# Every third weight block of the outer projections turned on TensorE, key rows made by a product, weights split three units ahead

**Profile.** The page is one execution under the profiler, slowest core; times in us unless marked ns, Lnnn a source line. Parts: engine busy times, 40 slices in busy tenths (PEclk is TensorE's granted clock), DMA queues, the critical chain, the costliest instruction groups (busy, mean ns, idle before and its releaser), DMA issues.

```text
span 554.2 us, 11741 instructions
## 1 busy us (share of the span) xinstructions
PE 496.8 (90%) x4272; PEld 362.5 (65%) x4272; DVE 381.0 (69%) x855; ACT 268.5 (48%) x457; POOL 117.2 (21%) x152
## 2 busy tenths in 40 slices
PE   5979898898839999999999799797999999999986
PEld 5845554454527767776776456764888887788862
DVE  5797784554426777777767654798876676766777
ACT  3523333333517777776775311233555554554651
POOL 4453454344421100111010000142001010000550
PEclk8889999999969999999999789999999999999998
DMA  8499999999977779777776394619789879878933
GB/s 293 176 234 229 228 208 233 228 223 227 226 199 176 187 176 183 187 182 166 181 183 113 78 217 86 192 48 294 217 229 282 242 207 304 269 205 224 298 147 114
DMA packets 181743, 112.10 MB, mean 202 GB/s; under 512 B 125436, under 2 KB 166596, under 8 KB 181704
## 3 DMA queue, kind: packets, MB, share of 16 engines
q1 hardware_dynamic: 175200, 97.01, 71.2%
q0 software_dynamic: 5280, 11.70, 6.9%
q10 hardware_dynamic: 1224, 2.87, 1.4%
HBM read 74.57 MB, written 7.10 MB: 147 GB/s over the span
## 4 chain that ended last, share of the span: by engine, by line
PE 39%; DMA 24%; DVE 16%; issue 10%; ACT 7%; POOL 1%; ACTq 1%; DVEq 1%; POOLq 0%
DMA edge_mask<-val,place 20%; PE bank L1059 12%; PE bank L718 10%; PE bank L1073 7%; DMA w<-xn 3%; DVE xn L1488 2%; PE bank L830 2%; ACT xn L1173 2%; PE bank L694 2%; DVE w L1727 1%; DMA etw<-_L_gnn_edge_type_weights 1%; DVE pt L1482 1%; ACT w L1307 1%; PE bank L848 1%; ACT y L1254 1%
## 5 line engine op out<-in xcount | busy, mean ns | idle before, releaser
L718 PE MATMUL bank<-xt_hi,w 128*128 128x384 f16 (+1 forms) x416 | 98.7, 317 | 13.6 <-DMA w<-xn 10.5
L1059 PE MATMUL bank<-xn,w 128*128 128x224 f16 x800 | 95.3, 259 | 1.8 <-DVE kt_hi L1941 1.2
L1059 PEld LDWEIGHTS bank<-xn,w 128*128 128x128 f16 x800 | 76.6, 98 | 3.6 <-DVE kt_hi L1941 2.1
L1488 DVE SCALAR_TENSOR_TENSOR xn<-raw,xn 128x1024 f16<-128x1024 f32 x53 | 64.9, 1227 | 10.3 <-ACT xn L1173 10.0
L1307 ACT ACTIVATE w<-raw 128x1024 f16<-128x1024 f32 x45 | 47.1, 1053 | 45.8 <-PE bank L1059 26.1
L1727 DVE SCALAR_TENSOR_TENSOR w<-raw,w 128x1024 f16<-128x1024 f32 x45 | 56.1, 1249 | 17.0 <-ACT w L1307 16.7
L718 PEld LDWEIGHTS bank<-xt_hi,w 128*128 128x128 f16 x416 | 40.0, 99 | 41.7 <-issue 6.9
L622 POOL DMA_INDIRECT edge_mask<-val,place x48 | 50.9, 1061 | 67.1 <-DMA edge_mask<-val,place 60.2
L718 PE MATMUL bank<-xt_lo,w 128*128 128x384 f16 (+1 forms) x208 | 64.8, 317 | 0.0
L1173 ACT ACTIVATE xn<-raw 128x1024 f16<-128x1024 f32 x53 | 55.5, 1051 | 9.5 <-DMA w<-xn 9.5
L1231 ACT ACTIVATE probs<-masked,negmax 128x384 f32<-128x384 f32 x48 | 29.5, 614 | 31.3 <-DVE negmax L1627 29.9
(11 more groups left out here) (263 smaller groups left out, 971.9 us busy)
## 6 DMA issues: line engine op xcount, KB each, us to landing
raw<-in_L_ffn_w SPq DMA_DIRECT2D x62, 512.0 KB, 4.7
raw<-in_L_gnn_wq SPq DMA_DIRECT2D x8, 512.0 KB, 5.0
raw<-in_L_gnn_wk SPq DMA_DIRECT2D x8, 512.0 KB, 4.6
raw<-in_L_gnn_wv SPq DMA_DIRECT2D x8, 512.0 KB, 4.4
raw<-in_L_gnn_wiq SPq DMA_DIRECT2D x8, 512.0 KB, 4.6
raw<-in_L_gnn_wik SPq DMA_DIRECT2D x8, 512.0 KB, 4.3
raw<-in_L_gnn_wiv SPq DMA_DIRECT2D x8, 512.0 KB, 4.3
raw<-in_L_gnn_wo SPq DMA_DIRECT2D x8, 512.0 KB, 4.1
```

The source lines that it names most:

```text
L718: mm = pe.matmul(acc, w[wi][:, k, :], act[ai][:, k, :], start=(k == 0 and wi == 0 and ai == 0), stop=(k == KD - 1 and wi == 1))
L1059: mm = pe.matmul(bank[which][:, 0:CAP], w[wi][:, k, :], xe[ai][:, k, :], start=(k == 0 and wi == 0 and ai == 0), stop=(k == KD - 1 and wi ...
L1488: dve.scalar_tensor_tensor(out=nat[:, 1, :], in0=raw[k][:], scalar=W_SCALE, in1=nat[:, 0, :], op0=ALU.mult, op1=ALU.subtract).then_inc(w_l ...
```

**Old kernel.**

| | before |
|---|---|
| median of 3 runs | 557.38 us (556.89 to 558.92) |
| the profiled execution | 555.92 us, span 554.2 us |
| mean granted TensorE clock | 0.969 |
| TensorE matmul busy | 496.8 us, 90% |
| VectorE busy | 381.0 us, 69% |
| ScalarE busy | 268.5 us, 48% |
| GpSimd busy | 117.2 us, 21% |
| DMA | 112.10 MB, mean 202 GB/s |
| chain of waits, mask's indirect DMAs | 20% |

**Computes.**

```python
_build_mask: mask = full((N, N), -inf); mask[src, dst] = softplus(w)[edge_type - 1]; empty diagonal = softplus(w)[3]
q = x @ wq.T + bq;  k = x @ wk.T + bk;  v = x @ wv.T + bv            # the outer projections
q2, k2, v2 = (q @ wiq.T + biq), (k @ wik.T + bik), (v @ wiv.T + biv)   # by 16 heads of 64: the inner ones
attn = softmax(q2 @ k2.T / 8 + mask);  out = (attn @ v2) @ wo.T + bo
# the layer's own x is layernorm(x); what comes out is added to x:  x = x + out
x = x + moe(layernorm(x))                                             # 4 of 8 experts can be chosen, top 2
```

**Modification.** In the outer stage the third, sixth, ... block (k % 3 == 2) is transposed on TensorE as float32, from the loaded rows, in front of the unit two before its own, and is split as it leaves PSUM, as the first two are. The row of keys of a batch is made by a product of float16 ends with a matrix that holds 384 and 1, in place of the broadcast and the transpose. A comparison takes all later batches of its group along, and its twelve groups lie in units 1 to 17. GpSimd waits once for each group of four writes. Each block is split three units ahead, in place of two, ahead of the unit's own eviction; the edge DMAs and the small activations of the edge weights are placed otherwise at the start.

```diff
+        def on_pe(it, k, outer):
+
+            return outer and (k % 3 == 2 or (isinstance(it, int) and it == 0 and k < 2))
+
+        def nth_on_pe(it, k):
+            return k if isinstance(it, int) and it == 0 and k < 2 else 2 + 2 * it + k // 3
+
         def turned(k):
-            return k // 3 + (1 if k % 3 == 2 else 0)
-
-        keys_per_unit = [[0, 2, 1, 1, 1, 1], [1, 1, 1, 1, 1, 1]]
+            return k // 3 - (7 if k % 3 == 2 else 0)
+
+        keys_per_unit = [[0, 1, 1, 0, 1, 1], [0, 1, 1, 0, 1, 1], [0, 1, 1, 0, 1, 1]]
+        KEY_ROUNDS = len(keys_per_unit)
         GROUPS = NB // 4
         group_of = [n // 2 + (GROUPS // 2 if n % 2 else 0) for n in range(GROUPS)]
         WARM_UP = 24
...
                 u = 6 * it + k
                 sp.wait_ge(w_lo, u + 1)
-                if u < 2:
+                if on_pe(it, k, it < 4):
                     return
-                if u >= 3:
-                    sp.wait_ge(mm_done, u - 2)
-                src = wn_first if u == 2 else wn[k % 3]
+                sp.wait_ge(mm_done, u - 2)
+                src = wn[k % 3]
                 sp.dma_start_transpose(wbt[k % 3][:].rearrange("p h k c -> p (h k) c"),
                                        src.rearrange("p h d -> p (h d)")).then_inc(w_landed[k % 3], 16)
...
-            for n in group_of:
-                pool.tensor_copy(keyb[:, 4 * n:4 * n + 4, :],
-                                 edge[:, 3, 4 * n:4 * n + 4].unsqueeze(2).to_broadcast([P, 4, P])
-                                 ).then_inc(keyb_ready, 1)
-
...
-            def write_batch(c, b):
-
-                pool.wait_ge(mask_written[c], 16 * (b % (NB // 2) + 1))
-                pool.indirect_dma_start(mask_dram[c], bass.IndirectOffsetOnAxis(ap=place[:, b:b + 1], axis=0),
-                                        val[:, b:b + 1], None).then_inc(mask_written[c], 16)
-
-            for n in range(0, GROUPS, 2):
-                pool.wait_ge(places_ready, n + 2)
+            pool.tensor_copy(upper16[:], upper).then_inc(consts, 1)
+
+            def write_group(c, s):
+
+                pool.wait_ge(places_ready, 2 * s + c + 1)
+                pool.wait_ge(mask_written[c], 16 * (4 * s + 1))
                 for j in range(4):
-                    for c in range(2):
-                        write_batch(c, 4 * group_of[n + c] + j)
+                    b = 4 * group_of[2 * s + c] + j
+                    pool.indirect_dma_start(mask_dram[c], bass.IndirectOffsetOnAxis(ap=place[:, b:b + 1], axis=0),
+                                            val[:, b:b + 1], None).then_inc(mask_written[c], 16)
+
+            for s in range(GROUPS // 2):
+                for c in range(2):
+                    write_group(c, s)
...
-            def w_ready(it, k):
-
-                if isinstance(it, int) and it == 0 and k < 2:
-                    pe.wait_ge(w_lo, k + 1)
+            def w_ready(it, k, outer=False):
+
+                if on_pe(it, k, outer):
+                    pe.wait_ge(w_lo, 6 * it + (k + 1))
...
             def key_turns(n):
 
-                pe.wait_ge(keyb_ready, n + 1)
                 if n >= 2:
                     pe.wait_ge(keys_compared, n - 1)
                 for j in range(4):
-                    mm = pe.transpose(score_bank[n % 2][:, P * j:P * (j + 1)], keyb[:, 4 * group_of[n] + j, :], ident[:])
+                    b = 4 * group_of[n] + j
+                    mm = pe.matmul(score_bank[n % 2][:, P * j:P * (j + 1)], ends_mul[:, b:b + 1].to_broadcast([2 * NB, P]),
+                                   ends16[:], start=True, stop=True)
                 mm.then_inc(keys_turned, 1)
 
...
-            def weight_turns(u):
-
-                pe.wait_ge(raw_in[u], 16)
-                if u == 1:
-                    pe.wait_ge(w_lo, 1)
+            def weight_turns(it, k):
+
+                pe.wait_ge(raw_in[k], 16 * it + 16)
+                if not (isinstance(it, int) and it == 0 and k == 0):
+                    pe.wait_ge(w_lo, k if isinstance(it, int) and it == 0 and k < 3 else 6 * it + (k - 2))
                 for half in range(2):
                     for j in range(4):
-                        k = 4 * half + j
-                        mm = pe.transpose(bank[half][:, P * j:P * (j + 1)], raw[u][:, P * k:P * (k + 1)], ident[:])
+                        kk = 4 * half + j
+                        mm = pe.transpose(bank[half][:, P * j:P * (j + 1)], raw[k][:, P * kk:P * (kk + 1)], ident[:])
...
+            def turn_ahead(it, k):
+
+                if k % 3 == 0:
+                    weight_turns(it, k + 2)
+
             def outer_unit(it, k):
 
-                w_ready(it, k)
+                turn_ahead(it, k)
+                w_ready(it, k, True)
                 pe.wait_ge(y_hi, 6 * it + (k - 1))
                 pe.wait_ge(y_ready, 6 * it + (k - 1))
...
+            def w_turned_hi(it, k):
+
+                nth = nth_on_pe(it, k)
+                if not (isinstance(it, int) and it == 0 and k < 3):
+                    act.wait_ge(mm_done, 6 * it + (k - 2))
+                for half in range(2):
+                    act.wait_ge(w_turned, 2 * nth + (half + 1))
+                    ins = act.activation(wb[k % 3][0][:, 4 * half:4 * half + 4, :],
+                                         bank[half][:].rearrange("p (k c) -> p k c", k=4), ACT.Copy, scale=W_SCALE)
+                    ins.then_inc(w_half if half == 0 else w_hi, 1)
+
+            def w_part(it, k, outer=False):
+
+                if on_pe(it, k, outer):
+                    w_turned_hi(it, k)
+                    return
+                act.wait_ge(raw_in[k], 16 * it + 16)
+                if not (isinstance(it, int) and (6 * it + k < 5 or 6 * it + k == 26)):
+                    act.wait_ge(w_landed[k % 3], 32 * it + 16 * (turned(k) - 1))
+                act.activation(wn[k % 3][:, 0, :], raw[k][:], ACT.Copy, scale=W_SCALE).then_inc(w_hi, 1)
...
+            def w_ahead(it, k, outer=False):
+
+                last = isinstance(it, int) and it == 3
+                if outer and k % 3 == 0 and not (isinstance(it, int) and 6 * it + k == 0):
+                    w_part(it, k + 2, True)
+                if not outer or k % 3 != 2 or (last and k == 5):
+                    w_part(it if k < 3 else it + 1, (k + 3) % 6, outer and not (last and k >= 3))
...
             def compare_keys(n):
 
                 dve.wait_ge(keys_turned, n + 1)
-                if n >= 2:
-                    dve.wait_ge(keys_compared, n - 1)
+                if n >= 1:
+                    dve.wait_ge(keys_compared, n)
+                at = 0
                 for j in range(4):
-                    b = 4 * group_of[n] + j
-                    ins = dve.scalar_tensor_tensor(out=same[:, P * (4 * (n % 2) + j):P * (4 * (n % 2) + j + 1)], in0=score_bank[n % 2][:, P * j:P * (j + 1)],
-                                                   scalar=edge[:, 3, b:b + 1], in1=upper[:], op0=ALU.is_equal,
-                                                   op1=ALU.mult, accum_out=later[:, b:b + 1])
+                    b, width = 4 * group_of[n] + j, P * (4 - j)
+                    ins = dve.scalar_tensor_tensor(out=same16[:, at:at + width], in0=score_bank[n % 2][:, P * j:4 * P],
+                                                   scalar=edge[:, 3, b:b + 1], in1=later_than[:, 0:width],
+                                                   op0=ALU.is_equal, op1=ALU.mult, accum_out=later[:, b:b + 1])
+                    at += width
...
-                dve.tensor_scalar(place[:, part], kept[:, part], spare[:, 0:1], None, ALU.add).then_inc(places_ready, 1)
+                dve.tensor_tensor(place[:, part], kept[:, part], spare[:], ALU.add).then_inc(places_ready, 1)
...
-            w_part(8, 2)
```

More of the change, by code:

```diff
@@ L110, in gnn_moe_kernel @@
         ident = sb("ident", [P, P])
-        upper = sb("upper", [P, P])
+        later_than = sb("later_than", [P, 4 * P])
+        upper = later_than[:, 0:P]
         iota_i = sb("iota_i", [P, N], I32)
         iota = sb("iota", [P, N], F16)
+        ends_i = sb("ends_i", [2 * NB, P], I32)
+        ends16 = sb("ends16", [2 * NB, P], F16)
         edges_i = sb("edges_i", [NB, 3, P], I32)
         edges_f = sb("edges_f", [NB, 4, P])
+        ends_mul_f = sb("ends_mul_f", [2 * NB, NB])
+        ends_mul = sb("ends_mul", [2 * NB, NB], F16)
         edge = sb("edge", [P, 4, NB])
@@ L121, in gnn_moe_kernel @@
         kept = sb("kept", [P, NB])
-        spare_i = sb("spare_i", [P, 1], I32)
-        spare = sb("spare", [P, 1])
+        spare_i = sb("spare_i", [P, 4], I32)
+        spare = sb("spare", [P, 4])
         key_off = sb("key_off", [P, NB])
@@ L130, in gnn_moe_kernel @@
         same = sb("same", [P, 8 * P])
+        same16 = same[:].bitcast(F16)
         etw = sb("etw", [P, 4])
@@ L201, in gnn_moe_kernel @@
         tok_f = sb("tok_f", [P, NE * ST])
-        mask_dram = [nc.dram_tensor(f"edge_mask{c}", [N * N + P, 1], F32).ap() for c in range(2)]
```

(140 more changed lines are left out.)

10 lines of the change are left out of this document (3 added, 7 removed).

**Effect.** The kernel now needs 3.2% less time.

The changed kernel takes 538.88 us (median of 4 runs, 536.49 to 541.95) where the kernel before takes 557.13 us (4 runs, 554.71 to 558.92). The ratio is 0.9678, 95% interval 0.9615 to 0.9741. The profiled execution of after is its slowest of the four, 541.95 us with a span of 540.0 us; so the two traces differ by 14.2 us and not by the 18.2 us of the medians. Its mean granted clock was 0.975 where the other three executions of the changed kernel had 0.984 to 0.990, so the trace shows more time at the low clock than they had.

The account below looks back on a forecast made before the run. Bounds: TensorE, waiting for DMA-transposed blocks in the outer projections, and the serial mask-write chain. 557.4 - 3.5 (key rows; waits and turns cancel at 9.4) - 9 (idle stretch) - 2.5 (clock) gave about 542.5 us, range 535 to 550.

Parts of the forecast that it names:

- The mask chain: Serial indirect DMAs writing the edge mask: mask there around 115 us, TensorE's idle stretch before the scores shrinks, minus 9 us.
- the clock, which doesn't fall there any more: TensorE's granted clock at the 160 to 165 us stretch: no fall after the idle stretch, about 2.5 us given back.
- strongest way to the other side: VectorE's wider comparisons, 0.8 us more per group, set the pace of the first 18 units: about 561 us; slower 0.03.
- A third of the transposes away: Outer projections: fewer DMA transposes leave about 3 of 12.4 us of TensorE's waits for weight blocks, minus 9.4 us.
- Turns on TensorE, plus 9.4 us: Outer projections: TensorE turns eight more blocks, 64 transposes at 1.17 us a block, plus 9.4 us.
- Key rows: Key rows become float16 products on TensorE, about half of 7.0 us: minus 3.5 us.
- The outer stage, minus 4 us: Outer projections: fewer waits, more turns and cheaper key rows together gain only about 4 us.

**Why the prediction was right, and where it was not.**

The time was forecast at 542.5 us with a range of 535 to 550, and 538.88 was measured, from 557.13. The main cause is the one forecast: the indirect DMAs that write the mask no longer wait for each other, so TensorE doesn't stand before the first scores (the wait there fell from 9.1 to 1.7 us; with the writes put back one after the other two thirds of the gain are lost). But grouping the writes alone gained nothing. It pays here because the weight blocks got slack at the same time, by turns on TensorE and by the third unit of lead, and for the latter the prediction had no term.

**The mask chain: right, a little too large.** It was forecast that GpSimd's waits for its own writes go, that the mask is there around 115 us, that TensorE's stand before the first scores shrinks by about 9 us to under 1, and that the clock, which doesn't fall there any more, gives back 2.5 us. GpSimd's waits fell from 48.0 to 1.2 us. The last write was issued at 108.35 us, and the reads of the mask landed by about 127 us, later than forecast but before the need. TensorE's wait shrank by 7.4 us, and from the last eviction of the inner round to the first softmax it was 13.7 us and is 4.2, so 9.5 us were won where 11.5 had been forecast for wait and clock. With the changed kernel's writes put back one after the other and all else kept, the ratio to the kernel before went from 0.968 (0.962 to 0.974) to 0.989 (0.986 to 0.993), TensorE stood 19.5 us at that place, and the granted clock was 0.50 from 141.7 to 162.2 us.

**That grouping the writes costs the outer stage nothing: the forecast had no term for it, and that was wrong.** With the grouping and its wider comparisons alone the kernel was 0.5% slower (ratio 1.0054, 1.0008 to 1.0100). The wait before the scores was gone, and the outer stage ended 16.6 us later: 24.8 us of waits for transposed blocks in place of 13.4, and 13.0 us of TensorE's work at about half clock in place of 3.4. The larger part, 11.5 us, arose in the two units in which the finished mask was read back, where one transpose took 14.17 us to land; what the grouping alone would win without these reads, no run shows. A smaller part is VectorE's: with two units of lead the split of the next block stands behind the comparisons of a group, and these took 1.97 us in place of 1.17. The added 0.80 us a group is just what the prediction estimated for its strongest way to the other side, VectorE setting the pace. But VectorE did not set it: TensorE waited there for transposes. In the changed kernel TensorE is busy all of the 20 us from 60 to 80 us, beside VectorE's 18.15.

**A third of the transposes away, so that 12.4 us of waits shrink to 3: one of two levers, the other not seen.** In the changed kernel the waits for blocks are 6.3 us. With grouped writes, keys over 18 units and neither turns nor third unit they were 23.1 us. With every third block on TensorE and the lead put back to two units, 14.9 us were left and the ratio was 0.986 (0.975 to 0.997). With the lead of three and all blocks transposed by DMA except the first three, 10.3 us were left and the ratio was 0.978 (0.971 to 0.985). So taking the lead back cost 8.6 us of waits and 1.8% of time, taking the turns back 4.0 us and 1.0%. Up to unit 21, ahead of most of what the reads of the mask do, 10.3 us of waits were left without the lead, 4.2 without the turns, and none with both. The ranking of the two is not settled by the times, since these two ran on different chips and their intervals overlap, and neither the key rows nor the rearranged start was taken back alone.

**Turns on TensorE, plus 9.4 us: too high.** 64 transposes are 8.3 us in the profile. Units without a key group or turn end 3.90 us apart (107.81 to 111.71), with a key group 4.12 apart (68.77 to 72.89), with a key group and a turn 5.01 (59.87 to 64.88): a turn costs 0.89 us, eight of them 7.1. Key rows cost 0.22 us a group against 0.44 before (units ended 4.34 apart there); 2.6 us saved where 3.5 was forecast.

**The outer stage, minus 4 us: right in sum, by luck.** At its end it had won 3.3 us, but as 9.7 us won up to unit 21 (the 22nd of 24) and 6.4 lost in the two units behind it, and the prediction had neither. Of the 9.7 us, 3.3 came before unit 2 was evicted, which the forecast put at nothing: the kernel before waited 2.9 us for a block there and ran at a clock of 0.50 from 31.4 to 34.8 us, the changed one waited 3.9 us for VectorE but at full clock. Not all of that belongs to the change, as the kernel with grouping alone, whose start is the old one, had unit 2 evicted only 1.3 us after the changed kernel. The other 6.3 us are in the main the waits that are gone (8.4 us between units 2 and 21) and the cheaper key rows (about 2 us), less seven turns (6.2 us); that makes an estimated 4 to 5 us, and the rest is not traced to a cause.

The 6.4 us lost are the two reads of the mask. In the kernel before they ran at 150 to 160 us, when TensorE stood still anyway; now they start at 109 and 115 us, among the transposes of the last outer blocks. One transpose then landed after 13.84 us, TensorE stood 6.3 us, and the granted clock fell to 0.56 in 120 to 125 us, the lower of its two levels (1.2 GHz) for most of that stretch, where it was 0.50 to 0.55 at 155 to 165 us before. So the clock was won back before the first scores and lost at another place. With the mask not read back that stall was absent, the clock stayed at 1.00 from 110 to 124 us, and the ratio was 0.958 (0.951 to 0.964) in place of 0.968 (0.962 to 0.974).

For the collision, the Trainium skill, page "DMA: Bandwidth & Descriptors", section "Queues, rings and completion order", says that each SDMA engine takes turns between the queues it has work for, a packet at a time. The trace agrees in that both queues were served in the same stretch: from 109 to 123 us the packets of GpSimd's queue took 29.7% of the engines' time and SyncE's 82.5%, and without the reads 0.5% and 105.2%. Why a transpose then lands so much later than these shares suggest, no run here shows.

The traces account for 14.2 of the 18.2 us between the medians: 3.3 in the outer stage, 1.1 in the inner round, 9.5 before the first softmax and 0.3 behind it. The other 4 us are not shown; the traced execution was the slowest of the four and had the lowest clock.

**What to carry to other kernels.**

A serial chain that ends last can be shortened at no gain, or at a loss, if what runs beside it has no slack. Look at what the faster chain adds to the engine that feeds the next bottleneck (here 0.8 us more of comparisons in front of a split), and at where its own last transfers now fall (here two reads of 576 KB among DMA transposes: 6.4 us in the changed kernel; with the grouping alone 11.5 us of the loss arose in the two units beside them). A longer lead may cost no work: here the third unit used the same three buffers for split blocks, and when blocks arrive late by less than a unit it is worth trying before the work is moved to another engine. And price an overlapped step by the distance between the ends of units with and without it (0.89 us), not by the busy time of its instructions (8.3 us for eight, 1.04 each). The same holds for a group of instructions that overlap: the sum of the comparisons' rows was 26.4 us, what they took 23.6.

**What the runs showed of the hardware.**

- Two reads of 576 KB beside DMA transposes made the time to landing of one transpose 13.84 us, where the medians over the stage were 5.4 us without the reads and 6.5 us with serial writes, and the reads themselves took 13.2 and 11.9 us to land. Loads of 512 KB issued in that stretch took 10.4 and 12.4 us, against 3.8 and 5.1 in the same places without the reads.
- An indirect DMA of 128 elements cost GpSimd 0.96 us at least (1.16 on average in the changed kernel) and 0.30 us between two: 48 of them took from 35.2 to 109.3 us in the changed kernel, GpSimd waiting only 5.2 us of it for keys; in the kernel before, one after the other, they took from 35.1 us to the last landing at 154.8.
- Stalls of TensorE went with a granted clock at its lower level. In the changed kernel TensorE stood 6.3 us up to 122.7, and the clock was 0.72 over 118 to 124 us and 0.50 over 124 to 126.5 us. With the grouping alone it stood 3.7 us up to 45.1, and the clock was 0.51 over 43.5 to 50.4 us, so that the product behind the stall took 6.66 us, where a unit of the changed kernel at full clock followed the last after 3.90. Not every stall did so: behind one of 2.9 us up to 110.3, in the same kernel, the clock was 1.00 over 104 to 118 us.
